# Decoder block, self-attention stage: where row scores, second-sample query projections, VectorE's half of projections and filler matmuls stand in the order of work

## Chip, cores and metric

The program runs on one core of one Trainium2 chip. The metric is the device time of one launch in microseconds. A launch makes two rounds of an identical body, and each round takes two of the four samples ("slots") through all six stages, A to F.

## What is computed

Six residual blocks follow one another; the change lies wholly in the first, causal self-attention over a layer-normed input.

```python
B, S, D, H = 4, 512, 128, 16          # batch, tokens, width, heads; dk = 8
x = x + _L0_attn_ref(_layernorm(x), L0_attn_W_qkv, L0_attn_W_o)

def _L0_attn_ref(x, W_qkv, W_o):
    Q, K, V = einsum('bsm,qhdm->qbhsd', x, W_qkv)
    scores = where(causal_mask, -1e30, einsum('bhqd,bhkd->bhqk', Q, K)) / sqrt(dk)
    attn = softmax(scores, axis=-1)
    ctx = einsum('bhqk,bhkd->bhqd', attn, V)
    return concat_heads(ctx) @ W_o.T
```

The other five (cross-attention with rotary positions, a mixture of 8 experts, a quantised attention, a second cross-attention, a mixture of 16 experts) are the stages B to F and are not touched.

## The kernel before

Every engine has an instruction stream of its own, written as a loop over numbered steps with counting semaphores between engines. An engine works its stream strictly in the order written, so a wait holds back all that follows it on that engine.

Stage A has 64 score steps. A head pair `t` (0 to 15 over two samples) takes four steps, one for each block of 128 query rows, so `i = 4t + r`; a group of four heads takes eight steps. At step `i` of stage A:

- **Row scores** (L723): TensorE forms two score tiles (one for each head) of `(r+1)*128` columns in a pair of the banks 0 to 3, alternating by step. It first waits for `a_max >= i - 1`: the row maxima of step `i - 2` must have been taken from the same banks. VectorE takes the maxima of step `i` (L1342) into `M4`; the first instruction of that part of its loop waits for the scores.
- **Keys-first scores** (L709): three head pairs later (`ts = i // 4 - 3`), with the maxima folded into the queries, TensorE forms scores with the keys on the partitions in banks 4 and 5. ScalarE takes the exponentials (L1042) into `PT`, GpSimd clears the masked corner of each diagonal block (L1571).
- **Value burst** (L755): at every step with `i % 8 == 5` from 21 on, 32 instructions in the trace (16 products, each in two passes) form one head group's values in bank 6. At the next step ScalarE copies bank 6 out to `OTa` (L1034, semaphore `a_otc`).
- **Pieces**: single jobs placed by hand in the table `PIECES` (`_place`), run in the same order on all engines. TensorE does its part at the end of the step, and writes to bank 7 unless `PIECE_BANK` says otherwise. `K<g>` and `Q<g>` are projections of one head group (L629); ScalarE writes one half of the result (L981 for K, L979 for Q), then VectorE adds the other (L1182) and frees the bank. `M<g>` turns the maxima (L633, transposes) and VectorE adds them into the queries (L1187). `O<g>` turns `OTa` (L633) and VectorE divides by the row sums (L1192, L1193). `V`, `oT`, `oW` (L639: output projection, then the residual add L1199 and layer-norm statistics L1155 on VectorE), `ctx`, `kv`, `fold` are others; `K0` to `K7` of stage B stand at steps 67 to 75. A piece waits until the piece before it in its bank is freed (`bank_free_at`): Q, K and M of stage A look only at their own bank, all others at every piece before them.
- **Fillers** (L766): two matmuls of identity by mask into bank 6 whose result nobody reads, at the end of each step from 8 to 76 other than those with `i % 8` of 5 or 6. At `i % 8 == 7` they first wait for the copy of bank 6. That is 53 steps and 106 matmuls a round.

The second sample's `K<g>` stand at steps 22, 30, 38 and 46, its `Q<g>` at 23, 31, 39 and 47, `M<g>` at 8g+9, `O<g>` at 8g+24. So the bursts at 29, 37 and 45 close eight steps which hold a K and a Q projection, one O and one M.

Of the kernel before, what the change touches and what calls it, by code (L numbers as in the profile page):

```python
# [32 lines left out]
P = 128  # L33
B, S, D = 4, 512, 128
T = S // P
H = 16
# [6 lines left out]
MT0 = E0 * M0 // P  # L43
# [9 lines left out]
PAIRS = H // 2  # L53
NG = H // 4
# [1 line left out]
PT_W = 1280  # L56
PT_AT = (0, 512, 1024, 896)
FILLS = 6
FILL, FILL_FROM = 2, 8
VSTRIDE = H * (P + DK)  # L60
UNITS = T * H
SLOTS = 2
# [5 lines left out]
PIECES = {st: {} for st in STAGES}  # L68


def _place(stage, step, *piece):
    PIECES[stage].setdefault(step, []).append(piece)


FIRST = [("A", 0, "T"), ("A", 0, "K0"), ("A", 0, "Q0")]
PIECE_BANK = {("A", 0, "K0"): 4, ("A", 0, "Q0"): 5, ("A", 0, "K1"): 6, ("A", 0, "K2"): 6}
for _i, _s, _p in ((1, 0, "K1"), (2, 0, "Q1"), (4, 0, "V"), (5, 0, "K2"), (6, 0, "Q2"), (11, 0, "K3"), (13, 0, "Q3"),
                   (14, 1, "T"), (21, 1, "V"), (22, 1, "K0"), (23, 1, "Q0"), (30, 1, "K1"), (31, 1, "Q1"),
                   (38, 1, "K2"), (39, 1, "Q2"), (46, 1, "K3"), (47, 1, "Q3")):
    _place("A", _i, "A", _s, _p)  # L80
for _g in range(2 * NG):
    _place("A", 8 * _g + 9, "A", _g // NG, f"M{_g % NG}")
    _place("A", 8 * _g + 24, "A", _g // NG, f"O{_g % NG}")
    if _g == NG - 1:
        _place("A", 51, "A", 0, "oT")
        _place("A", 53, "A", 0, "oW")
# [54 lines left out]
for _e in range(4, E1):  # L141
# [6 lines left out]
SPLITS.update({_e: (8 * _e - 12, 8 * _e - 10) for _e in range(5, E1)})  # L148
SPLIT_AT = {i: [(e, k) for e in SPLITS for k in range(2) if SPLITS[e][k] == i] for i in range(8 * E1)}

STEPS = {"A": 4 * SLOTS * PAIRS + 17, "B": SLOTS * H + 8, "C": SLOTS * MT0 + 6, "D": 2 * UNITS + 20,
         "E": 0, "F": SLOTS * E1 * FT1 + 9}
ORDER = list(FIRST) + [p for st in STAGES for i in range(STEPS[st]) for p in PIECES[st].get(i, [])
                        if p[2] not in ("gate2", "xq", "x2", "exp", "probs", "rank0", "rank1", "rank2")]
NTH = {p: n for n, p in enumerate(ORDER)}
# [3 lines left out]
def bank_free_at(p):  # L159

    n = NTH[p]
    if p[0] == "A" and p[2][0] in "QKM" or n == 0:
        mine = PIECE_BANK.get(p, 7)
        before = [NTH[q] for q in ORDER[:n] if PIECE_BANK.get(q, 7) == mine]
        return max(before + [0]) + 1 if n else 0
    return n


def ln_no(stage, s):
# [67 lines left out]
def decoder(nc, x, ctx_tok_d, mask_t, const_f, const_b, w_first, w_small, b_wq, b_wk, b_wv, b_wo,  # L237
            c_g, c_u, c_d, f_w1, f_w2, out):
    with ExitStack() as stack:
# [10 lines left out]
        bank = [low_banks[:, i, :] for i in range(4)]  # L250
# [61 lines left out]
        C = sb("C", [P, SLOTS, D])  # L312
# [146 lines left out]
        KK = carver(weights_r3)([P, NG, S], F32R)  # L459
        QS = carver(weights_r0)([P, NG, S], F32R)  # L460
# [20 lines left out]
        rs = {n: sem(n) for n in names}  # L481
# [80 lines left out]
        with nc.Fori(0, ROUNDS) as rnd:  # L562
            with nc.Block() as block:
# [22 lines left out]
                def _(pe):  # L586
# [4 lines left out]
                    def piece(stage, s, name):  # L591
# [24 lines left out]
                            pe.wait_ge(rs["piece_free"], bank_free_at((stage, s, name)))  # L616
                        if stage == "A" and name[0] == "M":
                            pe.wait_ge(rs["a_m"], NG * s + int(name[1]) + 1)
                        if stage == "A" and name[0] == "O":
                            pe.wait_ge(rs["a_otc"], NG * s + int(name[1]) + 1)  # L620
                        if name == "T" and stage == "D":
# [78 lines left out]
                    def rows(t, h):  # L700

                        at = QROWS * (2 * (t % 2) + h)
                        return slice(at, at + QROWS)

                    def keys_first(t, n, h, kt, at):
# [3 lines left out]
                        return mm(bank[4 + n % 2][:, at:at + width], KK[rows(t, h), g, kt * P:kt * P + P],  # L709
                                  QS[rows(t, h), g, kt * P:S], start=True, stop=True)  # L710

                    for i in range(STEPS["A"]):
                        r = i % 4
                        t, ts = i // 4, i // 4 - 3
                        nk = (r + 1) * P
                        if i < 4 * SLOTS * PAIRS:
                            s, g = t // PAIRS, t % PAIRS // 2
                            if t % 2 == 0 and r == 0:
                                pe.wait_ge(rs["piece_free"], NTH["A", s, f"Q{g}"] + 1)
                            if i >= 2:  # L720
                                pe.wait_ge(rs["a_max"], i - 1)
                            for h in range(2):
                                last = mm(bank[2 * (i % 2) + h][:, 0:nk], QS[rows(t, h), g, r * P:r * P + P],  # L723
                                          KK[rows(t, h), g, 0:nk], start=True, stop=True)
                            last.then_inc(rs["a_s"], 1)
                        if 0 <= ts < SLOTS * PAIRS:
                            n = FILLS * ts + (0, 2, 3, 4)[r]
                            if ts % 2 == 0 and r == 0:
                                pe.wait_ge(rs["piece_free"], NTH["A", ts // PAIRS, f"M{ts % PAIRS // 2}"] + 1)
                            if n >= 2:  # L730
                                pe.wait_ge(rs["a_exp"], n - 1)
                            if r == 0:
                                keys_first(ts, n, 0, 0, 0).then_inc(rs["a_st"], 1)
                                if n:
                                    pe.wait_ge(rs["a_exp"], n)
                                keys_first(ts, n + 1, 1, 0, 0).then_inc(rs["a_st"], 1)
                            elif r < 3:
                                keys_first(ts, n, r - 1, 1, 0)
                                keys_first(ts, n, r - 1, 3, 3 * P).then_inc(rs["a_st"], 1)
                            else:  # L740
                                keys_first(ts, n, 0, 2, 0).then_inc(rs["a_st"], 1)
                                pe.wait_ge(rs["a_exp"], n)
                                keys_first(ts, n + 1, 1, 2, 0).then_inc(rs["a_st"], 1)
                        if i >= 21 and i % 8 == 5:
                            G = i // 8 - 2
                            s, g = G // NG, G % NG
                            if g == 0:
                                pe.wait_ge(rs["piece_free"], NTH["A", s, "V"] + 1)
                            if G:
                                pe.wait_ge(rs["a_otc"], G)  # L750
                            for kt, sel in ((0, 1), (1, 2), (3, 3), (2, 4)):
                                pe.wait_ge(rs["a_sel"], 8 * G + 4 + sel)
                                for j in range(4):
                                    o = PT_AT[kt]
                                    last = mm(bank[6][QROWS * j:QROWS * j + VC, kt * P:S], Vs[s][:, kt, 4 * g + j, :],  # L755
                                              PT[(2 * G + j // 2) % 3][:, j % 2, o:o + S - kt * P], start=(kt == 0),
                                              stop=(kt == 2))
                            last.then_inc(rs["a_pv"], 1)
                        pieces("A", i)
                        if FILL_FROM <= i < 4 * SLOTS * PAIRS + 13 and i % 8 not in (5, 6):  # L760
                            if i == FILL_FROM:
                                pe.wait_ge(rs["piece_free"], NTH["A", 0, "K2"] + 1)
                            if i % 8 == 7 and i >= 23:
                                pe.wait_ge(rs["a_otc"], i // 8 - 1)
                            for _ in range(FILL):
                                mm(bank[6][:], ident_b, causal_b, start=True, stop=True)  # L766


# [3 lines left out]
                    for i in range(STEPS["B"]):  # L772
# [31 lines left out]
                        if j >= 0 and j % 2 == 1 and j < SLOTS * H:  # L804
                            p = j // 2
# [326 lines left out]
                def _(dve):  # L1132
# [180 lines left out]
                    def pieces(stage, i):  # L1313
                        for p in PIECES[stage].get(i, []):
                            piece(*p)
# [12 lines left out]
                    for i in range(STEPS["A"]):  # L1328
                        if i == 1:
                            stats(1, range(T), True)  # L1330
                        if i in (3, 4):
                            s = i - 3
                            chain(v.bn_stats(cst6[:, s, :], C[:, s, :]))
                            v.bn_aggr(cmv[:, s, :], cst6[:, s, :]).then_inc(rs["cstats_ready"], 1)
                        if i < 4 * SLOTS * PAIRS:
                            t, r = i // 4, i % 4
                            dve.wait_ge(rs["a_s"], i + 1)
                            q = 2 * (t % 2)
                            dst = M4[:, t // 2 % 2, r, :].rearrange("p (j c) -> p j c", c=QROWS)[:, q:q + 2, 3 * DK]
                            both = score2[i % 2][:, :, 0:(r + 1) * P]  # L1340
                            for h in range(2):
                                ins = v.tensor_tensor_reduce(both[:, h, :], both[:, h, :], causal_b[:, S - (r + 1) * P:S],  # L1342
                                                             -1.0, -NEG, ALU.add, ALU.min, dst[:, h:h + 1])
                            ins.then_inc(rs["a_max"], 1)
                        pieces("A", i)

                    for i in range(STEPS["B"]):
                        if i < SLOTS * H:
# [330 lines left out]
```

## Time and profile before

| | us |
|---|---|
| Median of 3 runs | 1566.28 |
| Lowest and highest | 1563.93 and 1578.06 |
| The profiled execution, whole | 1571.54 |
| Its span of instructions | 1569.9 |
| Mean granted TensorE clock | 0.937 of full |

The span is the time from the first to the last instruction of the profiled execution. The granted clock is the share of full speed that TensorE was allowed: 1.00 is 2.4 GHz, 0.50 is 1.2 GHz, and a value between them is a stretch that saw both. An idle time in square brackets in a row is that of the engine just before the instruction, with the instruction that released it.

### The profile page before, as it was taken

How to read it: one execution, taken by the hardware profiler on the slowest of the kernel's cores; microseconds unless marked ns; L12 is line 12 of the kernel's file. 1: busy time of each engine (PE TensorE's matmuls, PEld its weight loads, DVE VectorE, ACT ScalarE, POOL GpSimd, SP SyncE). 2: the span in 40 equal slices, each digit the busy share in tenths (PEclk: the TensorE clock that was granted, in tenths of full speed). 3: DMA queues.
4: the chain of work that ended last, by engine and by line, in shares of the span. 5: the costliest groups of instructions: out<-in, count | busy, mean ns of one | idle time of the engine just before them, and what ended most of it. 6: DMA issues, size and time to landing. Idle time of an engine off the chain costs nothing.

```text
span 1569.9 us, 24854 instructions
## 1 busy us (share of the span) xinstructions
PE 1310.2 (83%) x7526; PEld 834.5 (53%) x7626; DVE 1053.9 (67%) x2935; ACT 827.8 (53%) x1670; POOL 624.2 (40%) x1103
## 2 busy tenths in 40 slices
PE   3888899897676677999859898998976766789997
PEld 1334577643444455777623345775434444567775
DVE  4566444456998867888745654444569978578886
ACT  1455244435896755665414543443358967456563
POOL 3123122104787643544321231121047876434543
PEclk9899999999999888999957989999999998989998
DMA  6000000000000010111000000000000000101110
GB/s 256 1 1 1 1 1 1 1 0 1 2 2 1 8 48 14 48 48 43 27 16 1 1 1 0 1 1 1 1 1 2 2 1 15 41 21 48 41 43 28
DMA packets 16786, 30.23 MB, mean 19 GB/s; under 512 B 1465, under 2 KB 7047, under 8 KB 16263
## 3 DMA queue, kind: packets, MB, share of 16 engines
q1 hardware_dynamic: 16647, 28.57, 5.5%
q8 instruction: 64, 1.05, 0.3%
q14 instruction: 75, 0.61, 0.1%
HBM read 27.52 MB, written 1.05 MB: 18 GB/s over the span
## 4 chain that ended last, share of the span: by engine, by line
PE 33%; POOL 6%; DVE 5%; issue 4%; ACT 2%; POOLq 0%; DVEq 0%; ACTq 0%
POOL shared_bd L1593 3%; PE low_banks L921 2%; PE low_banks L922 2%; PE low_banks L923 2%; PE low_banks L779 2%; PE bank L766 2%; PE low_banks L788 2%; PE bank L629 2%; PE low_banks L909 1%; PE bank L755 1%; PE low_banks L723 1%; PE low_banks L837 1%; PE low_banks L911 1%; PE low_banks L910 1%; PE bank L846 1%
## 5 line engine op out<-in xcount | busy, mean ns | idle before, releaser
L1621 POOL TENSOR_SCALAR hidden_r<-shared_bd 128x512 fp32r<-128x512 f32 x256 | 188.2, 736 | 223.1 <-ACT shared_bd L1118 196.5
L1481 DVE TENSOR_TENSOR hidden_r<-shared_bd,hidden_r 128x512 fp32r<-128x512 f32 x256 | 187.4, 746 | 58.7 <-POOL hidden_r L1621 58.7
L1593 POOL TENSOR_SCALAR shared_bd<-shared_bd,drin 128x512 bf16<-128x512 f32 x256 | 194.0, 758 | 72.3 <-DVE drin L1427 54.4
L869 PE MATMUL low_banks<-cb,shared_bd 128*128 128x128 bf16 x1024 | 108.8, 233 | 103.4 <-POOL shared_bd L1593 58.6
L1104 ACT ACTIVATE shared_bd<-shared_bd 128x512 f32<-128x512 f16 x256 | 159.7, 626 | 52.5 <-DVE shared_bd L1439 27.6
L1118 ACT ACTIVATE shared_bd<-low_banks,small 128x512 f32<-128x512 f32 x172 | 118.3, 689 | 114.9 <-DVE hidden_r L1481 83.1
L869 PEld LDWEIGHTS low_banks<-cb,shared_bd 128*128 128x128 bf16 x1024 | 65.2, 102 | 170.5 <-POOL shared_bd L1593 134.4
L1342 DVE CUSTOM_DVE_ANT_0 low_banks<-low_banks,cb 128x128 f32<-128x128 f32 (+3 forms) x256 | 119.8, 516 | 46.5 <-PE low_banks L723 45.1
L921 PE MATMUL low_banks<-hidden_r,weights_r 128*128 128x512 f32 x256 | 109.9, 429 | 15.9 <-DVE hidden_r L1481 15.8
L1421 DVE COPY shared_bd<-low_banks 128x512 bf16<-128x512 bf16 x256 | 105.8, 413 | 19.8 <-PE low_banks L869 18.7
L1097 ACT ACTIVATE shared_bd<-low_banks 128x512 f16<-128x512 f32 x172 | 102.3, 596 | 19.2 <-PE low_banks L861 6.0
L1052 ACT ACTIVATE shared_bd<-low_banks 128x512 f32<-128x512 f32 x64 | 38.2, 597 | 132.8 <-PE low_banks L788 132.8
L884 PE MATMUL bank<-shared_bd,masked_v 128*128 128x128 bf16 x1024 | 107.4, 232 | 0.0
L1581 POOL TENSOR_TENSOR shared_bd<-shared_bd,cf 128x128 f32<-128x128 f32 x64 | 29.1, 455 | 193.1 <-ACT shared_bd L1062 192.9
L922 PE MATMUL low_banks<-hidden_r,weights_r 128*128 128x512 f32 x256 | 102.6, 401 | 0.0
L923 PE MATMUL low_banks<-hidden_r,weights_r 128*128 128x512 f32 x256 | 102.4, 400 | 0.0
L1118 ACT ACTIVATE shared_bd<-bank,small 128x512 f32<-128x512 f32 x84 | 57.9, 689 | 73.9 <-DVE hidden_r L1481 56.9
L1042 ACT ACTIVATE shared_acf<-bank 128x512 f32<-128x512 f32 x132 | 64.5, 524 | 46.4 <-PE bank L709 45.8
L1571 POOL TENSOR_SCALAR_AFFINE_SELECT shared_acf<-shared_acf 128x256 f32<-128x256 f32 x88 | 34.7, 407 | 130.9 <-ACT shared_acf L1042 130.1
L1439 DVE TENSOR_SCALAR shared_bd<-shared_bd 128x512 f16<-128x512 f16 x256 | 86.5, 338 | 0.0
L909 PE MATMUL low_banks<-hidden_r,weights_r 128*128 128x512 f32 x172 | 77.0, 448 | 6.5 <-DVE xTl L1250 5.6
L921 PEld LDWEIGHTS low_banks<-hidden_r,weights_r 128*128 128x128 f32 x256 | 49.3, 192 | 51.2 <-issue 22.5
(262 smaller groups left out, 3306.8 us busy)
## 6 DMA issues: line engine op xcount, KB each, us to landing
w1F<-in_f_w SPq DMA_DIRECT2D x32, 256.0 KB, 2.6
w2F<-in_f_w SPq DMA_DIRECT2D x32, 256.0 KB, 2.5
wBk<-in_b_wk SPq DMA_DIRECT2D x1, 1536.0 KB, 12.3
cb<-in_const_b SPq DMA_DIRECT2D x1, 1024.0 KB, 5.7
wBq<-in_b_wq SPq DMA_DIRECT2D x1, 1024.0 KB, 9.1
out<-shared_acf SPq DMA_DIRECT2D x4, 256.0 KB, 2.4
X<-in_x SPq DMA_DIRECT2D x4, 256.0 KB, 2.9
small<-in_w_small SPq DMA_DIRECT2D x1, 709.0 KB
```

Source lines behind the costliest of these rows:

```text
L869: last = tr(bf_bank(2 + j % 2)[:, k * P:k * P + P], Pb[:, j % 3, k * P:k * P + P], ident_b)
L884: last = mm(bank[4 + g % 2][:, 0:P], Vmd[:, k, h * P:h * P + P], PTd[:, j % 3, k * P:k * P + P], start=False, stop=(h == H - 1 and k == T ...
L921: mm(bank[2 + g % 2][:], wh, hh[:, j % 3, :], start=(f == 0), stop=False)
L922: mm(bank[2 + g % 2][:], wh, hl[:, j % 3, :], start=False, stop=False)
L923: mm(bank[2 + g % 2][:], wl, hh[:, j % 3, :], start=False, stop=(f == FT1 - 1)).then_inc(rs["f_dn"], 1)
L1104: av(Ed[:, j % 3, :], y16[:, j % 3, :], ACT.Exp, bias=-MAGIC / GRID, scale=1.0 / GRID, accum_out=dsum[:, j % 4:j % 4 + 1]).then_inc(rs["d_ ...
L1118: av(hid1[:, i % 2, :], score[i % 3][:], ACT.Gelu, bias=b1F[:, e * FT1 + f:e * FT1 + f + 1]) \
L1342: ins = v.tensor_tensor_reduce(both[:, h, :], both[:, h, :], causal_b[:, S - (r + 1) * P:S], -1.0, -NEG, ALU.add, ALU.min, dst[:, h:h + 1])
L1421: v.tensor_copy(PTd[:, j % 3, :], bf_bank(2 + j % 2)[:, 0:S]).then_inc(rs["d_ptc"], 1)
L1481: v.tensor_tensor(hl[:, j % 3, :], hid1[:, j % 2, :], hh[:, j % 3, :], ALU.subtract) \
L1593: g.tensor_scalar(Pb[:, j % 3, :], Ed[:, j % 3, :], drin[:, j % 4:j % 4 + 1], 8.0, ALU.mult, ALU.add).then_inc(rs["d_p4"], 1)
L1621: g.tensor_scalar(hh[:, i % 3, :], hid1[:, i % 2, :], 1.0, 1.0, ALU.mult, ALU.mult).then_inc(rs["f_hi"], 1)
```

## The change

Four edits, all in stage A:

1. At a burst step, the row scores of the next step are issued ahead of the burst, and left out at that next step (`scores(i + 1)`).
2. The second sample's `Q<g>` projections go to bank 6, the burst's bank, in place of bank 7. They wait for the copy of the burst before (`a_otc`); the next burst waits for their release.
3. VectorE does its half of the second sample's K and Q projections one step later, ahead of that step's other pieces but behind its maxima. TensorE's and ScalarE's parts stay where they were.
4. `O<g>` moves from step 8g+24 to 8g+26 (the last from 80 to 81), and the fillers from two at six of eight steps to three, three and two at `i % 8` of 2, 3 and 4, from step 10 on: 72 a round.

```diff
-FILL, FILL_FROM = 2, 8
+FILL, FILL_FROM = (0, 0, 3, 3, 2, 0, 0, 0), 10
+PIECE_BANK.update({("A", 1, f"Q{_g}"): 6 for _g in range(NG)})
-    _place("A", 8 * _g + 24, "A", _g // NG, f"O{_g % NG}")
+    _place("A", min(8 * _g + 26, 81), "A", _g // NG, f"O{_g % NG}")
-STEPS = {"A": 4 * SLOTS * PAIRS + 17, ...
+STEPS = {"A": 4 * SLOTS * PAIRS + 18, ...
+def second_projection(p):
+    return p[0] == "A" and p[1] == 1 and p[2][0] in "KQ"

 # TensorE, in piece()
+    if stage == "A" and name[0] == "Q" and s:
+        pe.wait_ge(rs["a_otc"], int(name[1]) + 1)

 # TensorE, stage A
+    def scores(i):
+        ... the row scores of step i, with their two waits ...
     for i in range(STEPS["A"]):
+        burst = i >= 21 and i % 8 == 5
+        if i < 4 * SLOTS * PAIRS and not (i >= 22 and i % 8 == 6):
+            scores(i)
         ... keys-first scores ...
-        if i >= 21 and i % 8 == 5:
+        if burst and i + 1 < 4 * SLOTS * PAIRS:
+            scores(i + 1)
+        if burst:
             G = i // 8 - 2
+            if 1 <= G <= NG:
+                pe.wait_ge(rs["piece_free"], NTH["A", 1, f"Q{G - 1}"] + 1)
             ...
         pieces("A", i)
-        if FILL_FROM <= i < 4 * SLOTS * PAIRS + 13 and i % 8 not in (5, 6):
+        if FILL_FROM <= i < 4 * SLOTS * PAIRS + 13 and FILL[i % 8]:
-            if i % 8 == 7 and i >= 23:
-                pe.wait_ge(rs["a_otc"], i // 8 - 1)
-            for _ in range(FILL):
+            if i % 8 == 2 and i >= 26:
+                G = i // 8 - 3
+                pe.wait_ge(rs["a_otc"], G + 1)
+                if G < NG:
+                    pe.wait_ge(rs["piece_free"], NTH["A", 1, f"Q{G}"] + 1)
+            for _ in range(FILL[i % 8]):
                 mm(bank[6][:], ident_b, causal_b, start=True, stop=True)

 # VectorE, stage A
-                        pieces("A", i)
+                        for p in PIECES["A"].get(i - 1, []):
+                            if second_projection(p):
+                                piece(*p)
+                        for p in PIECES["A"].get(i, []):
+                            if not second_projection(p):
+                                piece(*p)
```

## Rows read from the trace of the kernel before

**Rows 1.** The page: busy time, share of the span and instructions of each engine.
```profile
PE 1310.2 (83%) x7526; PEld 834.5 (53%) x7626; DVE 1053.9 (67%) x2935; ACT 827.8 (53%) x1670; POOL 624.2 (40%) x1103
```

**Rows 2.** Windows, burst to burst, round one: length, busy by engine, clock, DMA, GB/s.
```profile
69.90:88.66 18.76, 16.04 (x107) 7.87 (x107) 10.54 (x39) 9.54 (x21) 3.59 (x11) 0.91 0.01 2
...
102.97:117.28 14.31, 12.33 (x91) 5.45 (x90) 10.25 (x38) 7.72 (x16) 3.60 (x10) 1.00 0.00 1
117.28:132.05 14.77, 12.79 (x93) 5.89 (x92) 10.50 (x38) 8.30 (x17) 3.60 (x10) 1.00 0.00 1
132.05:145.53 13.48, 11.44 (x93) 5.74 (x92) 10.22 (x45) 6.48 (x14) 6.23 (x18) 1.00 0.01 2
145.53:158.77 13.24, 12.87 (x94) 7.20 (x94) 6.51 (x20) 7.04 (x15) 6.38 (x18) 1.00 0.01 1
158.77:177.14 18.37, 16.31 (x113) 10.39 (x116) 7.71 (x21) 5.39 (x11) 2.92 (x7) 0.91 0.00 0
```

**Rows 3.** Windows of round two, same columns.
```profile
847.80:866.50 18.70, 16.15 (x110) 7.82 (x114) 10.54 (x39) 9.54 (x21) 3.60 (x11) 0.91 0.01 2
...
909.90:927.60 17.70, 15.84 (x96) 7.15 (x98) 10.75 (x45) 6.47 (x13) 8.76 (x24) 0.68 0.00 0
...
941.80:958.77 16.97, 15.03 (x113) 9.49 (x116) 7.73 (x21) 5.39 (x11) 2.91 (x7) 1.00 0.00 0
...
918.00:930.00 12.00, 12.00 (x52) 4.31 (x54) 6.28 (x25) 3.98 (x8) 7.36 (x19) 0.50 0.00 1
```

**Rows 4.** TensorE in order of time, steps 38 to 42: start us, us, engine, line.
```profile
105.25 0.44 PE L723 MATMUL low_banks<-weights_r 32*128 32x384 f32 x2
...
106.73 0.50 PE L723 MATMUL low_banks<-weights_r 32*128 32x512 f32 x2
...
108.46 1.12 PE L629 MATMUL bank<-xnT,first 128*128 128x512 f32 x2 [1.23 <-DVE weights_r L1182]
...
111.15 0.65 PE L633 MATMUL bank<-cf,shared_bd 128*128 128x128 f32 x4 [0.70 <-DVE weights_r L1182]
...
112.60 0.66 PE L633 MATMUL bank<-cf,M 128*128 128x128 f32 x4
113.09 0.59 PE L766 MATMUL bank<-cb 128*128 128x512 bf16 x2
113.61 0.44 PE L723 MATMUL low_banks<-weights_r 32*128 32x384 f32 x2
```

**Rows 5.** VectorE in order of time, steps 33 to 40.
```profile
98.28 0.43 DVE L1342 CUSTOM_DVE_ANT_0 low_banks<-low_banks,cb 128x256 f32<-128x256 f32 x1 [0.17 <-PE low_banks L723]
...
99.02 0.68 DVE L1187 TENSOR_TENSOR weights_r<-weights_r,bank 128x512 fp32r<-128x512 f32 x1
...
100.82 0.70 DVE L1342 CUSTOM_DVE_ANT_0 low_banks<-low_banks,cb 128x512 f32<-128x512 f32 x1
...
102.08 0.33 DVE L1342 CUSTOM_DVE_ANT_0 low_banks<-low_banks,cb 128x128 f32<-128x128 f32 x1
...
105.73 0.57 DVE L1342 CUSTOM_DVE_ANT_0 low_banks<-low_banks,cb 128x384 f32<-128x384 f32 x1 [1.90 <-PE low_banks L723]
...
107.65 0.75 DVE L1182 SCALAR_TENSOR_TENSOR weights_r<-bank,cf,weights_r 128x512 fp32r<-128x512 f32 x1 [0.78 <-ACT weights_r L981]
```

**Rows 6.** ScalarE in order of time, steps 39 and 40.
```profile
109.62 0.69 ACT L979 ACTIVATE weights_r<-bank,cf 128x512 fp32r<-128x512 f32 x1 [1.45 <-PE bank L629]
110.49 1.09 ACT L1042 ACTIVATE shared_acf<-bank 128x512 f32<-128x512 f32 x2 [0.18 <-PE bank L709]
```

**Rows 7.** TensorE in order of time: `Q0` of the second sample at step 23.
```profile
76.85 2.07 PE L629 MATMUL bank<-xnT,first 128*128 128x512 f32 x2 [1.22 <-DVE weights_r L1182]
```

**Rows 8.** TensorE and VectorE in order of time, steps 53 to 56.
```profile
135.53 0.69 DVE L1199 TENSOR_TENSOR X<-X,bank 128x512 f32<-128x512 f32 x1 [2.81 <-PE bank L639]
...
138.71 0.33 PE L723 MATMUL low_banks<-weights_r 32*128 32x128 f32 x2 [1.18 <-DVE M L1342]
```

## Prediction made before the run

> **What bounds the kernel now.** I read the page first, then windows over stage A cut at the starts of the value bursts, then each engine's instructions in order of time inside two of those windows. In the page TensorE is busy for 83% of the span, VectorE for 67% [rows 1]. Both are means over six stages, so they only say where to look. The windows show what the change can reach. Seven stretches from burst to burst make up most of stage A in a round, and in those with a clock of 1.00 TensorE is busy for 12.33 of 14.31 us, or 12.87 of 13.24, while VectorE and ScalarE have several microseconds to spare [rows 2]. So TensorE sets the pace there, by its own work and by short waits. The reader should look for the two waits in [rows 4]: TensorE stands idle 1.23 us before the Q projection and 0.70 us before O, both times for VectorE's half of the projection before it, because all of them share bank 7. VectorE in turn stands idle 1.90 us [rows 5] while the burst keeps the next row scores waiting behind it. These are the waits that edits 1 to 3 aim at. Last, the clock. It falls to the half level within some windows: 0.91 in the first window of both rounds, 0.91 in one last window, and 0.68 in the window of round two whose twin in round one held 1.00 [rows 2, 3].
>
> **The price of a filler.** Two fillers delay the next step from 113.09 to 113.61, so one costs 0.26 us at full clock [rows 4]. A round loses 106 - 72 = 34 of them, 8.8 us if all were on the path, 17.7 us for both rounds. Most are not: where a wait follows, a filler costs nothing, as it only fills the wait.
>
> **Windows with second-sample K, Q, O and M (bursts 29 to 37, 37 to 45, 45 to 53).** I measure from the end of the burst, 105.25 [rows 4]. Before, K goes first, the scores of step 39 start at +1.49, Q at +3.22, O at +5.91, M at +7.36, and at +7.85 (113.09) O and M are both done, with the fillers of steps 39 and 40 in between. After:
>
> - Row scores of step 38 have gone ahead of the burst (about 0.2 us), so step 39 starts at +1.3. Q no longer waits for bank 7, but only for ScalarE's copy of the burst; it starts at about +1.8 and, at 1.06 us, ends at +2.9.
> - Step 40 follows at once. ScalarE's half of Q starts 1.16 us after TensorE's projection and takes 0.69 us [rows 4, 6], so it ends at +3.65, and step 40's exponentials stand behind it. The first takes about 0.55 (two take 1.09 [rows 6]), so keys-first scores of step 41 can start at +4.2. That is a new wait of up to 0.6 us. They and M run until about +4.9.
> - VectorE sees the scores of step 39 half a microsecond after TensorE starts them (105.25 to 105.73 [rows 4, 5]). From +1.8 it does: maxima of step 39, 1.26 (100.82 to 102.08 [rows 5]); K's half 0.75; maxima of step 40, 0.5 (two of 0.33 that overlap); Q's half 0.75; maxima of step 41, 0.74 (98.28 to 99.02); M's add 0.68 [rows 5]. The next starts about 0.08 before its forerunner's record ends, so this comes to about +6.4.
> - O now stands one step behind M, and must wait for M's add. TensorE has done the scores of step 42 by +5.35, waits about 1.1 us, and ends O at +6.9.
>
> So the pair is done 0.95 us earlier, with one step's scores (0.44 us) already out of the way: 1.4 us. After this point both orders have eight fillers, so nothing more is won. The 0.2 us of scores now ahead of the next burst come off: 1.2 us for each window, or 3.6 a round. The saving is two waits (1.93) and four fillers (1.05) less two new waits (1.7). If the new waits come out at nothing, the gain is near 2.9; if VectorE falls another step behind it is near 0.5. I take 1.2, since every term but the hand-over times is a row.
>
> **First window (burst 21 to 29).** Q0 waits 1.22 us and then runs at half clock, 2.07 us against 1.12 [rows 7, 4]. The wait goes, but `ctx`, which needs every earlier bank freed, now waits for Q0's half at step 24, and O again waits for M. I take 0.9 us, from 0.5 (clock falls all the same) to 1.6 (it does not).
>
> **Window from 53 to 61.** Here the first edit gains nothing. Scores of step 54 go ahead of the burst, but VectorE has the residual add and statistics of `oW` between the maxima of 53 and of 54, and these wait for TensorE's `oW` behind the burst (135.53, [rows 8]). So TensorE still stands at step 56 until 138.71. Before, O and four fillers then covered the maxima of step 55 (1.26 plus a hand-over); now TensorE waits for them, and waits again for M's add ahead of O. From 138.71, I get 0.6 us longer. The bounds are -0.5 (two fillers really saved) and +1.3 (two full waits).
>
> **Window from 61 to 69 and after.** Four fillers go from steps 63 to 65, but there keys-first scores wait for exponentials and M for its bank, and O after M costs a wait of 0.5; steps 66 and 67 have one filler more each. I take +0.3 (from -1.0, all fillers on the path, to +0.6). From 69 to 77 stage B's key pieces go through bank 7 one after another, with O somewhere among them in either order; the fillers taken away lay in those waits: 0, plus or minus 0.5.
>
> **Steps 8 to 21.** Fillers at 8 and 9 lie in a wait; one more at each of 10, 11, 18 and 19 is on the path; six go at 15 to 17, where `ctx`, V0, M and V1 wait for one another anyway. I take +0.3, from -1.6 (six saved) to +1.0.
>
> **The sum.** 0.3 - 0.9 - 3.6 + 0.6 + 0.3 + 0 = -3.3 us a round, -6.6 in all, with the clock as before. No DMA is moved or added; the order on SyncE and GpSimd stays. The new waits ahead of a burst and of the fillers at `i % 8 == 2` ask for Q halves done several steps before, and cost nothing. Against the profiled execution's 1571.5 that is 1565; this execution stands 5.3 us above the median of 1566.3, and I put the prediction against the median: 1559.
>
> **What the clock can add.** A fall in the window from 53 to 61 costs 17.70 - 13.48 = 4.2 us, in the last window 18.37 - 16.97 = 1.4 us [rows 2, 3]. The change takes fillers out of exactly the stretches where TensorE waits: steps 55 to 57, and 71 to 73. The Trainium skill ("TensorE: Matmul & The Clock Gate", HAM oscillation) says that gaps between groups of matmuls bring the clock down, so that the group behind each gap starts slow; here the trace agrees in that each fall follows a wait. The same page (What's actually happening) has the clock return soon once TensorE works without pause. Here the trace differs: TensorE is busy for all of 918 to 930 at 0.50 [rows 3]. By the page's rule a fall would be over sooner and cost less than the 4.2 us of the rows; the cases below go by the rows.
>
> **Rivals.**
>
> A. *Forecast:* the sum above, clock falls as often as before. 1554 to 1564; chance 0.42.
>
> B. *The clock takes it back:* without fillers at 55 to 57 and 71 to 73 it falls in these windows in both rounds. Each happened in one round of two before. 4.2 + 1.4 - 6.6 = -1.0: 1565. For it: at 53 to 61 TensorE would have two waits and little work between 136 and 140. Against: round one held 1.00 there. Chance 0.25.
>
> C. *Slower: the clock falls in the windows with projections.* They held 1.00 in every one of six. Now Q is followed by a wait, a short M, a wait and O, without a filler for four steps. If each of n such windows pays 4.2 us, the time is 1566.3 - 6.6 + 4.2n: 1585 for all six, and slower than before from two on. Against: the share of idle between bursts is no greater than before (1.98 of 14.31 against 1.7 of 13.1). Chance 0.13.
>
> D. *The clock stays up where it fell:* shorter waits spare the first window's fall in both rounds (0.7 more each) and those of 4.2 and 1.4, and up to 2 in round two's slow beginning: 1566.3 - 6.6 - 9 = 1551. Chance 0.12.
>
> E. *The edits do not shorten the path:* VectorE, later by a step, holds TensorE as long as bank 7 did; 1564 to 1568. VectorE's 10.25 us of 14.31 speak against it. Chance 0.08.
>
> **How the numbers follow.** The predicted time is A's. The range from 1547 to 1574 takes in A, B, E, nearly all of D and the lower half of C, and so a little over 8 in 10 once the widths of the terms are counted. About 1% is what a measurement of this kernel can tell from no change: 1550.6 and 1582.0. Below lie about half of D, A's tail, and the case that the new waits come out at nothing in all six windows (10 us more): 0.2. Above lies the upper half of C, 0.07. Within: 0.73.
>
> **What would show it.** Burst to burst, the windows before the bursts at 37, 45 and 53 should be 13.1, 13.1 and 13.5 us; Q without a wait for VectorE; O waiting about 1 us for L1187; VectorE's idle time in the burst near nothing at step 38, but 2.8 us before L1199 as now; the window to 61 longer, at 14.1, or 18 and more at half clock. The prediction is wrong if projection windows shrink by over 2 us, or if their clock is below 1.00.

## The result, and the profile after

| | before | after |
|---|---|---|
| Median of 11 runs each, us | 1563.93 | 1581.5 |
| Lowest and highest | 1555.24 and 1578.06 | 1570.15 and 1591.86 |
| Profiled execution: time | 1571.54 | 1591.86 |
| Its span | 1569.9 | 1590.3 |
| Mean granted clock | 0.937 | 0.911 |

The ratio of after to before is 1.0103, 95% interval 1.0059 to 1.0146: slower by one per cent, where 1559 and a gain were forecast. The later comparisons share more runs of the kernel before (medians 1564.27, 1565.24 and 1564.77); each ratio below is against its own. The ratios leave out runs more than 1.5% above the fastest of their kernel, which are only two of the last kernel's twelve (1576.86 and 1578.87).

Neither profile is of a typical run. That of the changed kernel is of its slowest run of eleven, that of the kernel before lies 7.6 us above its median; the two differ by 20.3 us, the medians by 17.6. The lower clock is not peculiar to the profile: the mean granted clock of the changed kernel's runs is 0.911 to 0.923, and that of 23 later runs of the kernel before 0.929 to 0.949.

The page of the kernel after, each engine's busy time and the granted clock over 40 slices (in tenths of full speed); the first line answers to [rows 1]:

```profile
PE 1341.6 (84%) x7558; PEld 846.0 (53%) x7558; DVE 1051.0 (66%) x2935; ACT 826.1 (52%) x1670; POOL 626.8 (39%) x1103
...
PEclk9777999999999887999958778999989997989998
```

TensorE has 68 fillers less and is busy for 31.4 us more (1341.6 against 1310.2). The weight loads (PEld) show the 68: 7626 before, 7558 now; the matmul counts do not, as some matmul records are missing from the trace before. The work did not grow; it ran at a lower clock. The windows say where. They are cut where ScalarE starts to copy a burst, which is 0.1 us behind the burst's end; cut that way, the window of 14.31 in [rows 2] is again 14.31. The columns are those of [rows 2]; the first five rows are the windows up to the bursts at 37, 45, 53, 61 and 69 in round one, the others those up to 37, 45 and 53 and the one behind the burst at 69 in round two.

```profile
93.76:111.03 17.27, 16.11 (x85) 6.15 (x86) 9.97 (x37) 7.61 (x15) 3.62 (x10) 0.70 0.00 1
111.03:128.20 17.17, 16.01 (x85) 6.08 (x86) 9.96 (x37) 7.61 (x15) 3.62 (x10) 0.70 0.00 0
128.20:144.28 16.08, 14.92 (x89) 6.70 (x90) 8.93 (x33) 8.21 (x17) 3.62 (x10) 0.79 0.00 1
144.28:160.06 15.78, 12.91 (x89) 6.94 (x90) 11.76 (x48) 6.47 (x13) 8.75 (x23) 0.78 0.01 2
160.06:176.24 16.18, 14.84 (x87) 8.46 (x88) 5.01 (x13) 6.94 (x14) 3.62 (x10) 0.79 0.00 1
...
881.84:896.25 14.41, 13.25 (x85) 5.63 (x86) 9.89 (x37) 7.61 (x15) 3.62 (x10) 0.88 0.00 1
896.25:913.35 17.10, 15.94 (x85) 6.11 (x86) 9.97 (x37) 7.61 (x16) 3.62 (x10) 0.70 0.00 0
913.35:930.89 17.54, 16.39 (x89) 6.88 (x90) 8.94 (x33) 8.21 (x16) 3.62 (x10) 0.71 0.00 1
...
960.52:980.69 20.17, 18.13 (x104) 12.23 (x104) 7.63 (x20) 4.79 (x10) 2.92 (x7) 0.75 0.00 0
```

Before, cut in the same way, the windows up to 37, 45, 53 and 61 in round two:

```profile
868.87:883.19 14.32, 12.34 (x90) 5.44 (x92) 10.24 (x37) 7.73 (x16) 3.61 (x10) 1.00 0.00 1
883.19:897.50 14.31, 12.33 (x90) 5.42 (x92) 10.25 (x37) 7.72 (x15) 3.60 (x10) 1.00 0.00 1
897.50:912.28 14.78, 12.80 (x92) 5.90 (x94) 10.32 (x37) 8.31 (x16) 3.60 (x10) 1.00 0.00 0
912.28:931.12 18.84, 16.98 (x94) 7.28 (x96) 10.87 (x44) 6.47 (x13) 8.75 (x23) 0.64 0.01 1
```

Six windows with projections took 14.3 to 14.8 us at a clock of 1.00 before. Now each of the six sees a fall and takes 14.41 to 17.54. Over all seven windows of both rounds, the sum went from 215.05 to 234.35 us. That is 19.3 of the 20.4 us by which the two spans differ. The six windows with projections account for 12.8 of the 19.3; most of the rest lies in two windows that hold none, 13.23 to 16.18 us (up to 69, round one) and 16.88 to 20.17 (behind 69, round two), and in the first window of round two, 17.16 to 18.83.

Inside one such window, TensorE in order of time, from the keys-first scores that follow the burst at step 29 (these are steps 30 to 34; they answer to [rows 4], one group of heads earlier):

```profile
93.62 0.50 PE L716 MATMUL bank<-weights_r 32*128 32x384 f32 x2
...
95.53 1.12 PE L636 MATMUL bank<-xnT,first 128*128 128x512 f32 x2
96.59 0.33 PE L728 MATMUL low_banks<-weights_r 32*128 32x128 f32 x2
...
97.92 0.49 PE L716 MATMUL bank<-weights_r 32*128 32x384 f32 x2 [0.43 <-ACT shared_bd L1060]
98.35 0.66 PE L640 MATMUL bank<-cf,M 128*128 128x128 f32 x4
...
100.15 1.11 PE L640 MATMUL bank<-cf,shared_bd 128*128 128x128 f32 x4 [0.71 <-DVE weights_r L1205]
101.06 1.48 PE L784 MATMUL bank<-cb 128*128 128x512 bf16 x3
```

The edits of order do what they say. Q (L636) starts at +1.91 from the burst's end, with no wait for VectorE, where it started at +3.21. The keys-first scores wait 0.43 us for ScalarE, then come M and a wait of 0.71 us before O (L640, 100.15). But from O on everything takes the longer form: four transposes 1.11 us, where [rows 4] has 0.65, and three fillers 1.48. Two windows around that point show the level change:

```profile
93.62:99.60 5.98, 5.37 (x30) 2.46 (x26) 3.95 (x15) 4.80 (x10) 2.04 (x6) 1.00 0.00 0
99.60:108.50 8.90, 8.35 (x34) 2.96 (x38) 5.70 (x22) 2.81 (x6) 1.59 (x4) 0.52 0.01 2
```

Full clock until the wait before O, the half level (1.2 GHz) through nearly all that follows, and back at full clock only inside the next burst, from about 110 us on.

VectorE no longer stands idle during the burst, but the wait has moved behind it: the row scores of step 30 were ready early, those of step 31 were not.

```profile
95.65 0.70 DVE L1360 CUSTOM_DVE_ANT_0 low_banks<-low_banks,cb 128x512 f32<-128x512 f32 x1 [2.37 <-PE low_banks L728]
```

It was 1.90 us before [rows 5].

### The profile page after: what moved, and what is told of

Its sections match the earlier page's. It is cut to its first block and busy times, and to the rows that moved or that the text cites. A ratio compares the mean times of both kernels' runs of the same rounds, so it can differ in the third digit from the quotient of the medians.

```text
span 1590.3 us, 24836 instructions
## 1 busy us (share of the span) xinstructions
PE 1341.6 (84%) x7558; PEld 846.0 (53%) x7558; DVE 1051.0 (66%) x2935; ACT 826.1 (52%) x1670; POOL 626.8 (39%) x1103
```

## The experiments

Theory 1 was that missing fillers let the clock fall; theory 2 that the new order makes the falls, whatever the fillers do. The short diffs show the main lines; "..." stands for lines left out, among them waits that go with the edit.

**Fillers alone, on the kernel before.**

```diff
-FILL, FILL_FROM = 2, 8
+FILL, FILL_FROM = (0, 0, 3, 3, 2, 0, 0, 0), 10
...
```

> The kernel before with one edit: the fillers of the changed kernel (three, three and two at steps 2, 3 and 4 of each eight, from step 10 on) in place of two at six of eight steps. Theory 1 (the missing fillers let the clock fall): projection windows, 14.31 us before, become 16.5 to 18 at a mean clock of 0.6 to 0.8; the time is 1575 to 1585 although TensorE has 68 matmuls less. Theory 2 (the new order of Q, VectorE's half and O makes the falls): the windows stay at full clock and shrink by the fillers on the path to 13.5 to 14; the time is 1552 to 1562.

Measured: 1600.17 us, ratio 1.0217 (1.0163 to 1.0271). This one edit costs 36 us, more than the whole change. In its profile the windows up to the bursts at 37, 45 and 53 of round one:

```profile
97.85:117.16 19.31, 16.95 (x87) 6.60 (x88) 10.47 (x37) 7.60 (x16) 3.60 (x10) 0.65 0.00 1
117.16:133.90 16.74, 14.38 (x87) 5.97 (x88) 10.48 (x37) 7.60 (x15) 3.61 (x10) 0.80 0.00 0
133.90:148.47 14.57, 11.97 (x89) 5.40 (x90) 10.29 (x37) 8.10 (x17) 3.60 (x10) 1.00 0.00 1
```

The waits stand where they stood, 1.23 us before Q, while the one before O has grown from 0.70 to 1.13, since no fillers stand between the two now:

```profile
100.93 1.13 PE L629 MATMUL bank<-xnT,first 128*128 128x512 f32 x2 [1.23 <-DVE weights_r L1182]
103.62 1.12 PE L633 MATMUL bank<-cf,shared_bd 128*128 128x128 f32 x4 [1.13 <-DVE weights_r L1182]
```

So theory 1 holds for this edit. The time lies 15 us above what it expected. One window of three stays at 1.00, the third here and the second in round two (14.07 us), so which window falls is not fixed by the code alone.

**Order without bank 6, fillers as before.**

```diff
-PIECE_BANK.update({("A", 1, f"Q{_g}"): 6 for _g in range(NG)})
-FILL, FILL_FROM = (0, 0, 3, 3, 2, 0, 0, 0), 10
+FILL, FILL_FROM = 2, 8
...
```

> The changed kernel with Q back in bank 7 and the fillers as before (106 a round, at their old places). Kept: row scores ahead of the burst, VectorE's half of projections a step later, O two steps later. Theory 1: full clock in the projection windows, 13.8 to 14.8 us each, the time 1555 to 1568. Theory 2: falls in projection windows, 16 us and more each, the time 1575 or more.

Measured: 1594.28 us, ratio 1.0202 (1.0145 to 1.0259). Theory 1 misses here: all 106 fillers are back and the clock falls anyway. The row of a Q projection stands at the fall, with its window below:

```profile
108.75 1.71 PE L633 MATMUL bank<-xnT,first 128*128 128x512 f32 x2 [2.11 <-DVE weights_r L1192]
```

```profile
104.79:120.98 16.19, 14.08 (x89) 5.71 (x90) 9.94 (x37) 7.72 (x16) 3.61 (x10) 0.89 0.00 1
```

With VectorE's half of K a step later and Q still in K's bank, Q waits 2.11 us in place of 1.23, and O no longer waits. In sum TensorE is idle about as long as before (2.11 against 1.98 us), but in one stretch, and the Q behind it takes 1.71 us in place of 1.12. Edits 2 and 3 belong together. In these two runs the clock fell with a longer wait, or with fewer fillers around the waits; what fits both is waits and fillers together.

**All edits of order, fillers back.** Two fillers each at the ends of steps 7, 0 and 1, in the score banks, and two at steps 2 to 4: 106 a round again.

```diff
-FILL, FILL_FROM = (0, 0, 3, 3, 2, 0, 0, 0), 10
+FILL, FILL_FROM = (0, 0, 2, 2, 2, 0, 0, 0), 10
+    if 9 <= i < 4 * SLOTS * PAIRS + 13 and i % 8 in (0, 1, 2):
+        pe.wait_ge(rs["a_max"], min(i - 1, 4 * SLOTS * PAIRS))
+        for _ in range(2):
+            mm(bank[2 * (i % 2)][:], ident_b, causal_b, start=True, stop=True)
```

> The changed kernel with all its edits of order, but with two fillers each again at the ends of steps 7, 0 and 1 of each eight (written to the score banks ahead of the next step's scores, since bank 6 holds Q) and two at steps 2, 3 and 4: 12 for eight steps as before the change. Theory 1: the clock is as before the change or better (mean 0.93 or more), projection windows 13.1 to 13.9 us, the time 1552 to 1562, below the kernel before. Theory 2: the falls stay, 1575 or more.

Measured: 1554.83 us, ratio 0.9932 (0.9897 to 0.9967), faster than both kernels. The windows up to 37, 45 and 61 of round one:

```profile
84.44:97.14 12.70, 12.70 (x89) 5.65 (x90) 9.79 (x37) 7.72 (x16) 3.62 (x10) 1.00 0.01 1
97.14:109.83 12.69, 12.69 (x89) 5.65 (x90) 9.80 (x37) 7.73 (x15) 3.62 (x10) 1.00 0.00 1
...
122.89:140.60 17.71, 15.39 (x93) 7.02 (x94) 11.94 (x48) 6.48 (x13) 8.80 (x23) 0.71 0.00 1
```

TensorE is busy for the whole of 12.70 us: the fillers added lie in the waits, and the window is 1.6 us shorter than 14.31, with as many fillers. It is also 0.4 us shorter than the shortest expected. What is left is the window from 53 to 61, at 0.71 in both rounds.

**The same fillers, three of them ahead of O.**

```diff
+    def fillers(i):
+        ... the fillers of step i, with their waits, as they were ...
+    if i % 8 == 2:
+        fillers(i)
     pieces("A", i)
+    if i % 8 != 2:
+        fillers(i)
```

> The changed kernel with one edit: at step 2 of each eight the three fillers stand ahead of O instead of behind it, so that they fill TensorE's wait for M's add (0.71 us in the changed kernel's trace). No filler is added. Theory 1: the windows shrink by 0.7 us, and some of the falls are spared: 1560 to 1576. Theory 2: falls stay in every projection window, and the time shrinks by the wait alone: 1576 to 1580.

Measured: 1570.81 us, ratio 1.0048 (1.0018 to 1.0078), about 11 us below the changed kernel with not one matmul more. A window of the same place in its profile, and the instructions that stand in the place of the wait one window later:

```profile
90.75:103.23 12.48, 12.03 (x85) 5.31 (x86) 9.62 (x37) 7.61 (x15) 3.60 (x10) 1.00 0.01 1
```

```profile
108.85 0.82 PE L784 MATMUL bank<-cb 128*128 128x512 bf16 x3
109.63 0.66 PE L640 MATMUL bank<-cf,shared_bd 128*128 128x128 f32 x4
```

In these two profiles the window goes from 17.27 us at a clock of 0.70 to 12.48 at 1.00, and here all six windows with projections hold 1.00 (12.47 to 13.14 us). Some 0.4 of the 4.8 us is the shorter path: with the fillers behind O the window takes 12.91 at full clock, in the last run below, where O starts 6.53 us behind the burst as in the changed kernel. The rest, about 4.4, is the clock.

But these are the slowest of eleven runs (1591.86) and the fastest of twelve (1564.83), 27 us apart where the medians are 11 apart (9 by the ratios, whose intervals overlap). Over all runs the mean granted clock is nearly the same, 0.914 to 0.925 with a median of 0.921 here, 0.911 to 0.923 with a median of 0.918 in the changed kernel. So a gain in time is likely, and that most runs of this kernel keep their projection windows at full clock is not shown. In its profile the seven windows of both rounds sum to 201.5 us, 13.5 less than before, but the span is only 6.7 less. Most of the missing part lies behind stage A: 614.1 us behind the last burst, 608.8 before.

**Row scores ahead of the burst, alone.**

```diff
+    if burst and i + 1 < 4 * SLOTS * PAIRS:
+        scores(i + 1)
...
```

> The kernel before with edit 1 alone: the next step's row scores ahead of the burst. TensorE sets the pace and does the same work in another order, so if the edit is harmless the projection windows stay at 14.2 to 14.4 us and full clock, and the time is 1560 to 1568. If the edit takes part in the falls (VectorE runs ahead and TensorE then has longer waits at the projections), windows are over 16 us and the time is 1575 or more.

Measured: 1560.5 us, ratio 0.9978 (0.9951 to 1.0006). Not to be told from nothing; its projection windows, 14.50 us at 1.00, are 0.2 us longer than before. By itself edit 1 makes no fall there.

**O back at its old step, with the fillers back.**

```diff
-    _place("A", min(8 * _g + 26, 81), "A", _g // NG, f"O{_g % NG}")
+    _place("A", 8 * _g + 24, "A", _g // NG, f"O{_g % NG}")
```

> The kernel of the run with the fillers back (two at the ends of steps 7, 0, 1, 2, 3 and 4 of each eight, order of the changed kernel), with O back at step 8g+24 in place of 8g+26. Theory 1 (fillers and waits together set the clock; O's place matters little where fillers stand): windows 12.7 to 13.2, time 1552 to 1562. Rival (O two steps later is what makes the new order short, since at 8g+24 it must wait for VectorE's late half of Q): windows 13.5 and more with a wait of over 1 us before O, and falls: 1562 to 1580.

Measured: 1567.39 us, ratio 1.0021 (0.9992 to 1.0051); windows of 13.80 us at full clock and one of 15.37 at 0.89, against 12.70. The row that the rival asked for is there:

```profile
105.44 0.66 PE L640 MATMUL bank<-cf,shared_bd 128*128 128x128 f32 x4 [1.30 <-DVE weights_r L1204]
```

The rival holds in the wait and the time, and hardly in the falls (one window of six): the later O is worth 1.1 us a window in the new order.

**Fillers back, and those of step 2 ahead of O.** The kernel with all edits of order and twelve fillers in each eight steps, with its two fillers of step 2 ahead of O.

> The kernel of the run with the fillers back, with the two fillers of step 2 ahead of O in place of behind it. TensorE was busy for the whole of its 12.70 us windows there, so if no wait before O was left the window stays at 12.7 and the time at 1550 to 1560; if a wait was left, 12.2 to 12.5 and 1548 to 1556.

Measured: 1552.98 us, ratio 0.9937 (0.9912 to 0.9962), windows of 12.66 us. No wait was left before O there, so nothing is won over 12.70. Its time cannot be told from 1554.83.

**VectorE's part of `oW` a step later.**

```diff
-    return p[0] == "A" and p[1] == 1 and p[2][0] in "KQ"
+    return p[0] == "A" and (p[1] == 1 and p[2][0] in "KQ" or p[2] == "oW")
```

> The kernel of the run with the fillers back, with VectorE's part of oW (residual add and statistics, placed at step 53) a step later, behind the maxima of step 54. There the window from 53 to 61 took 17.7 us in both rounds at a mean clock of 0.71. If VectorE's order at step 54 is what starves TensorE and brings that clock down, the window is 12.8 to 13.8 us at full clock in both rounds and the time falls by 8 to 10 us, to 1543 to 1549. If the fall has another cause, the window stays above 16 us and the time within 3 us of 1555.

Measured: 1547.77 us, ratio 0.9881 (0.9842 to 0.992). The window from 53 to 61 in round one and round two:

```profile
124.09:137.25 13.16, 11.54 (x93) 5.77 (x94) 10.45 (x44) 6.47 (x13) 8.61 (x23) 1.00 0.01 2
...
893.88:912.74 18.86, 17.25 (x93) 7.39 (x94) 10.85 (x44) 6.47 (x14) 8.70 (x23) 0.64 0.00 1
```

At full clock it is 13.16 us, as expected, but in this profile only in one round of two. The profiled run is the slowest of its six (1552.49). The time is in the range of the first expectation, and its interval overlaps that of the kernel without this edit (0.9897 to 0.9967). So VectorE's order at step 54 has a part in the fall there, and a fall can come without it. The clearer pair follows in the last run but one: with this edit 13.16 us at 1.00 in both rounds, without it, in the kernel just above, 16.86 and 16.95 at 0.80.

**No fillers at all, on the kernel before.**

```diff
-FILL, FILL_FROM = 2, 8
+FILL, FILL_FROM = 0, 8
```

> The kernel before without any filler (0 of 106 a round), its order otherwise untouched. If fillers pay only through the clock, windows with projections take 16 us and more at a mean clock under 0.8, and the time is 1590 or more, although TensorE has 212 matmuls less. If fillers only cost their time, the time falls by up to 10 us, to 1554.

Measured: 1591.64 us, ratio 1.0159 (1.0121 to 1.0197), clock 0.892 in the profile. Two windows with projections at 0.70 and 0.80, one at 0.99:

```profile
94.90:111.70 16.80, 14.07 (x79) 6.34 (x80) 10.26 (x37) 7.65 (x15) 3.60 (x10) 0.70 0.00 0
111.70:128.07 16.37, 12.57 (x79) 5.30 (x79) 10.17 (x37) 7.61 (x16) 3.60 (x10) 0.80 0.00 1
128.07:142.06 13.99, 10.29 (x81) 4.95 (x82) 10.15 (x37) 8.14 (x16) 3.60 (x10) 0.99 0.01 1
```

At nearly full clock the window without fillers is 0.8 us shorter than before (13.99 against 14.78), so fillers cost time of their own and pay only through the clock. They pay here: 212 matmuls fewer, 27 us more. The kernel with 72 of them a round at steps 2 to 4 alone (1600) is no better than the one with none. The third window holds 0.99 although TensorE is idle for 3.70 us of it, and the two that fall have 2.73 and 3.80: idle time alone does not say which window falls.

**Fillers, order and `oW` together.**

> The two best edits together: fillers back at the ends of steps 7, 0, 1, 2, 3 and 4, those of step 2 ahead of O, and VectorE's part of oW a step later. If the gains add, 1543 to 1548; if the second gives nothing behind the first, 1548 to 1553.

Measured: 1544.61 us, ratio 0.9854 (0.9812 to 0.9897), the fastest by its median; its interval overlaps that of the kernel with `oW` late alone (0.9842 to 0.992), so the two cannot be told apart. The time is in the range for gains that add. In its profile, that of its slowest run of six, the windows up to 37, 53 and 61 of round two:

```profile
863.84:876.49 12.65, 12.60 (x88) 5.75 (x90) 9.75 (x37) 7.72 (x15) 3.62 (x10) 1.00 0.01 1
...
889.14:902.25 13.11, 12.81 (x92) 5.92 (x94) 9.87 (x37) 8.32 (x16) 3.63 (x10) 1.00 0.00 0
902.25:915.41 13.16, 11.40 (x92) 5.84 (x94) 10.45 (x44) 6.47 (x13) 8.66 (x23) 1.00 0.01 2
```

**Two fillers more, ahead of the waits.**

```diff
+    if 9 <= i < 4 * SLOTS * PAIRS + 13 and i % 8 == 0:
+        ... two fillers in a score bank, ahead of the scores ...
```

> The changed kernel with two fillers more in each eight steps, at the end of step 7, directly behind the Q projection where TensorE has no wait (three waits of the changed kernel come later, at steps 1 and 2). If the sum of TensorE's work over the eight steps decides on the clock, the falls go and the window is about 13.7 us, the time 1556 to 1566. If only work close to the waits counts, the falls stay as in the changed kernel: windows of 16 to 18 us, the time 1578 to 1588.

Measured: 1564.77 us, ratio 0.9983 (0.9951 to 1.0015). 17 us come back for 16 fillers a round, in the range of the first of the two expectations. (It speaks of three waits; the rows show two, of 0.43 and 0.71 us.) In its profile, that of its slowest run, the windows up to 37, 45 and 53 are 12.91, 14.43 and 13.31 us at clocks of 1.00, 0.88 and 1.00 in round one, and the same within 0.02 us in round two, so one fall in three is left. TensorE is idle for 1.16 or 1.17 us in each of them, as in the changed kernel: the two fillers shorten no idle time, and still most of the falls go. Other places ahead of the waits were not tried.

## Why the prediction was wrong

**The path at full clock: right in its order, and the gain rather too small.** The hand-walk gave Q at +1.8, M ending at +4.9, O after a wait of 1.1 us, and 13.1 us for a window. In the trace Q starts at +1.91, M ends at about +5.3, the wait is 0.71. The wait for ScalarE was 0.43 where up to 0.6 was allowed. No projection window of the changed kernel stayed at full clock, so its 13.1 was never seen as such; the last run, with the same path up to O, puts it at about 12.9. So each window gives 1.4 us in place of 1.2, once the clock is there. The forecast that VectorE would have almost no idle time at the burst missed: 2.37 us of it stand just behind. And the sum, 1566.3 - 6.6, is 1559.7 and was written as 1559; this changes nothing.

**Window from 53 to 61.** TensorE stood until VectorE had done `oW` and the maxima (1.73 us), as predicted, and waited again behind it (0.41). I put 0.6 us more on that and left the clock to rival B. In the changed kernel's profile the clock fell there in both rounds (0.78 and 0.79): 15.78 and 16.41 us against 13.48 and 18.84 before. In sum that is 32.19 against 32.32. So the falls of rival B came in both rounds, but its 4.2 us did not: each fall was a milder one, and the one that round two had before became cheaper. Behind 69 it fell in one round of two, as before (20.17 us at 0.75 in round two, 16.37 at 1.00 in round one).

**The step that failed: the argument against rival C.** The prediction wrote that the windows with projections would hold 1.00, as "the share of idle between bursts is no greater than before (1.98 of 14.31 against 1.7 of 13.1)", and gave C 0.13. The share fell even further than it said, to 1.16 us of idle in about 12.9, and the clock fell in six windows of six. So the share of idle is the wrong thing to look at: 1.98 us of it held 1.00 in all six windows before, 1.17 with two fillers more ahead of the waits in four of six, 1.16 here in none. What the argument left out, as far as the runs show it, is the work around the waits. The edit took the fillers out of steps 7, 0 and 1, so that only short instructions (row and keys-first scores, M's transposes) stand between two waits, and put two of the six behind them. The clock fell at the second wait. That missing fillers are the cause is shown by three runs: fillers alone, on the kernel before, cost 36 us; with them back in the new order the time is 1554.83, and with two of the six it is 1564.77, against 1581.5. That their place alone does it, with none added, is seen in one profile of the kernel with three fillers ahead of O.

**The price of a fall, and some luck.** Rival C's sum for six falls was 1585, and 1581.5 was measured, but not for its reasons alone. Its 4.2 us came from windows cut at the starts of the bursts, where the part of the fall that lies in the burst counts to the next window; cut behind the burst the same fall costs 18.84 - 13.48 = 5.4 us. In the changed kernel's profile the six falls cost 4.4, 4.3, 2.8, 1.5, 4.2 and 4.2 us (estimates: against 12.91 and 13.31 us for the same windows at full clock in the last run), 21 in sum where C counts 25, and another 6.5 us were lost in windows that C left alone.

**A sign was there in the rows.** In the kernel before the clock fell in the first window, where Q0 waited 1.22 us [rows 7], and held in a later one, where Q waited 1.23 us [rows 4]; the fillers behind Q are the same in both. Nearly the same wait, once with a fall and once without: a change that takes fillers from there is better charged with the fall in the forecast itself than left to a rival.

**The range.** It ended at 1574 because C held only 0.13, half of it left out. With C at even odds it would have reached 1585.

The Trainium skill ("TensorE: Matmul & The Clock Gate", HAM oscillation) puts falls of the clock down to long gaps between groups of matmuls, behind which the next group starts slow. The runs agree that the group behind a wait starts slow (O took 1.11 us in place of 0.66), and differ on the gaps: the waits at the falls shown here are of 0.4 to 2.1 us. The same page (What's actually happening) has the clock return once TensorE has been busy for a short while. Here it stayed at the half level for most of 99.6 to 108.5 with TensorE busy for 8.35 of 8.90 us.

**What stays open.** Which window falls in a given run: the same code at the same step had 0.88 in one round and 0.70 in the other. What quantity the clock answers to: neither the idle time of a window nor the number of its fillers orders all the runs. And what typical runs hold, since each kernel has one profile, in several cases of its slowest or fastest run.

## What to carry to other kernels

Before a filler or a piece is moved, list TensorE's waits with what stands between them, and not their sum: where the clock falls somewhere in the kernel at a pattern like the one to be made, charge the fall (here 1.5 to 4.4 us each, by estimate, in the windows with projections) to the forecast itself. Put fillers ahead of the instruction that waits, where they cost nothing as long as they fit into the wait; behind it they cost their time, and here they came when the clock was already down. An edit that postpones one engine's release of a bank (edit 3) is only safe with the edit that gives the next user another bank (edit 2).

## What had not been expected of the hardware

- The clock of a window may answer to the place of three matmuls: 0.70 with them behind a wait of 0.71 us, 1.00 with them ahead of it, in one profile each.
- Two fillers ahead of the waits left TensorE's idle time in a window as it was (1.16 us) and brought the falls from six windows of six to two of six.
- The same code with the same waits (0.52, 0.16 and 1.18 us, steps 53 to 55 of the kernel before) held 1.00 in round one and fell to 0.64 in round two.
- A kernel with 144 fillers in two rounds (1600.17 us) was not faster than one with none (1591.64) and 36 us slower than one with 212 (1564.27).
- Stages whose code is the same in all kernels still differ by some microseconds: 608.8 us behind the last burst of stage A in the profile of before, 614.1 in that with three fillers ahead of O. The clock differs too: in stretches of 50 us it was 0.93, 1.00, 0.93, 0.80 and 0.86 from 1161 us on in the first, 0.86, 1.00, 0.90, 0.76 and 0.83 from 1149 us on in the second.
